# First-layer product in three f16 passes on split operands

### What is the reference?

```python
A_norm = A + jnp.eye(n, dtype=A.dtype)
deg = jnp.sum(A_norm, axis=0) + jnp.sum(A_norm, axis=1) - jnp.diagonal(A_norm)
dinv = jax.lax.rsqrt(deg)
A_hat = A_norm * dinv[:, None] * dinv[None, :]
agg = jnp.einsum('nm,bmd->bnd', A_hat, features)
x = agg.reshape(-1, d)
h = jax.nn.relu(_batchnorm(x @ W1.T + b1, g1, be1))
out = h @ W2.T + b2
out = _batchnorm(out, g2, be2)
```

### What was edited?

The weights are scaled by 16 and kept as an f16 high half and an f16 low half (what the high half leaves). The mixed rows are scaled by 16 through `ahatT`; ScalarE writes their high half in f16, and VectorE writes the f16 low half as the difference of the PSUM value and the high half. The product is the sum of high x high, low weights x high rows, and high weights x low rows. The store divides by 256.

```diff
+AGG_SCALE = 16.0
-        w1T = sb("w1T", [P, H1, P])
+        w1T = sb("w1T", [P, 2, H1 * P], F16)
-        aggT = ring[:, 2, :].rearrange("p (k n) -> p k n", n=BANK)
+        aggT = ring[:, 2, :].bitcast(F16).rearrange("p (k s n) -> p k s n", k=2, s=2)
@@ TensorE
             def aggregate(c):
                 pe.wait_ge(x_loaded[c % 4], 16 * (c // 4 + 1))
-                wait(pe, agg_copied, c - 1)
+                wait(pe, agg_lo_done, c - 1)
...
             def channels(c):
-                pe.wait_ge(agg_copied, c + 1)
+                pe.wait_ge(agg_hi_done, c + 1)
                 wait(pe, chan_stored, H1 * (c - 1))
+                acc = [ps[:, 2 + 2 * (c % 2) + h, :] for h in range(H1)]
+                hi, lo = aggT[:, c % 2, 0, :], aggT[:, c % 2, 1, :]
                 for h in range(H1):
-                    nc.tensor.matmul(ps[:, 2 + 2 * (c % 2) + h, :], w1T[:, h, :], aggT[:, c % 2, :],
-                                     start=True, stop=True).then_inc(chan_summed, 1)
+                    cols = slice(h * P, (h + 1) * P)
+                    nc.tensor.matmul(acc[h], w1T[:, 0, cols], hi, start=True, stop=False)
+                    nc.tensor.matmul(acc[h], w1T[:, 1, cols], hi, start=False, stop=False)
+                pe.wait_ge(agg_lo_done, c + 1)
+                for h in range(H1):
+                    nc.tensor.matmul(acc[h], w1T[:, 0, h * P:(h + 1) * P], lo, start=False, stop=True)\
+                        .then_inc(chan_summed, 1)
@@ ScalarE
-            def copy_agg(c):
+            def agg_hi(c):
                 act.wait_ge(agg_summed, c + 1)
                 wait(act, chan_summed, H1 * (c - 1))
-                nc.scalar.activation(aggT[:, c % 2, :], ps[:, c % 2, :], ACT.Copy).then_inc(agg_copied, 1)
+                nc.scalar.activation(aggT[:, c % 2, 0, :], ps[:, c % 2, :], ACT.Copy).then_inc(agg_hi_done, 1)
...
             def store_channels(c):
...
-                                         ACT.Identity, bias=vec[:, VB1 + h:VB1 + h + 1])\
+                                         ACT.Identity, bias=vec[:, VB1 + h:VB1 + h + 1],
+                                         scale=1.0 / (AGG_SCALE * W_SCALE))\
@@ VectorE
-            step(nc.vector.tensor_scalar(ahatT[:], ps[:, 4, 0:P], dinv, None, ALU.mult))
+            step(nc.vector.tensor_scalar(ahatT[:], ps[:, 4, 0:P], dinv, AGG_SCALE, ALU.mult, ALU.mult))
-            for h in range(H1):
-                step(nc.vector.tensor_copy(w1T[:, h, :], ps[:, 7, h * P:(h + 1) * P]))
+            link(nc.vector.tensor_scalar(w1T[:, 0, :], ps[:, 7, 0:H1 * P], W_SCALE, None, ALU.mult))
+            step(nc.vector.scalar_tensor_tensor(w1T[:, 1, :], ps[:, 7, 0:H1 * P], W_SCALE, w1T[:, 0, :],
+                                                ALU.mult, ALU.subtract))
+            def agg_lo(c):
+                dve.wait_ge(agg_hi_done, c + 1)
+                nc.vector.tensor_tensor(aggT[:, c % 2, 1, :], ps[:, c % 2, :], aggT[:, c % 2, 0, :], ALU.subtract)\
+                    .then_inc(agg_lo_done, 1)
...
             step(nc.vector.tensor_copy(vec[:], ps[:, 6, 0:P]))
+            agg_lo(0)
...
             for c in range(CHUNKS):
+                if c + 1 < CHUNKS:
+                    agg_lo(c + 1)
                 channel_stats(c)
```

More of the change, by code:

```diff
@@ L296, in resnorm_gnn_kernel @@
         x_loaded = [sem(f"x_loaded{k}") for k in range(4)]
-        agg_summed, agg_copied = sem("agg_summed"), sem("agg_copied")
+        agg_summed, agg_hi_done, agg_lo_done = sem("agg_summed"), sem("agg_hi_done"), sem("agg_lo_done")
         chan_summed, chan_stored, chan_stats = sem("chan_summed"), sem("chan_stored"), sem("chan_stats")
@@ L767, in weights_hi @@
                                      scale=W_SCALE).then_inc(w_hi_done, 1)
-            copy_agg(0)
+            agg_hi(0)
             act.wait_ge(prep_dve, VEC_STEP)
@@ L772, in _ @@
                 if c + 1 < CHUNKS:
-                    copy_agg(c + 1)
+                    agg_hi(c + 1)
                 store_channels(c)
```

### What did one profiled run look like?

The page is one execution under the profiler, slowest core; times in us unless marked ns, Lnnn a source line. Parts: engine busy times, 40 slices in busy tenths (PEclk is TensorE's granted clock), DMA queues, the critical chain, the costliest instruction groups (busy, mean ns, idle before and its releaser), DMA issues.

```text
span 794.7 us, 11383 instructions
## 1 busy us (share of the span) xinstructions
PE 754.5 (95%) x3858; PEld 421.2 (53%) x3858; DVE 656.4 (83%) x1387; ACT 538.7 (68%) x856; POOL 318.3 (40%) x282
## 2 busy tenths in 40 slices
PE   7999979968999999998999999999999999999993
PEld 5666523337777777765444444444444444554441
DVE  4555557777898898875988888899999998989998
ACT  3777768842767767755888786868666767656561
POOL 1000000017788888870000000045269775394792
PEclk9999989977999999999999999999999999999996
DMA  8333140001332332310610000001011102110012
GB/s 218 101 94 95 42 102 0 0 0 54 106 87 74 107 86 75 107 54 1 266 53 1 1 0 1 1 1 41 2 40 41 40 1 107 67 40 28 1 40 92
DMA packets 62985, 45.01 MB, mean 57 GB/s; under 512 B 1578, under 2 KB 61396, under 8 KB 61908
## 3 DMA queue, kind: packets, MB, share of 16 engines
q1 hardware_dynamic: 62932, 44.33, 18.3%
HBM read 27.55 MB, written 16.78 MB: 56 GB/s over the span
## 4 chain that ended last, share of the span: by engine, by line
PE 72%; DVE 18%; ACT 6%; issue 2%; POOL 0%; DMA 0%; DVEq 0%
PE ps L608 10%; PE ps L609 9%; PE ps L617 9%; PE ps L584 8%; PE ps L547 7%; PE ps L622 6%; PE ps L614 6%; PE ps L613 6%; PE ps L539 4%; ACT work L803 4%; DVE ln_stats L1023 3%; DVE ring L1005 2%; DVE ring L1041 2%; DVE store L1052 2%; DVE work L988 1%
## 5 line engine op out<-in xcount | busy, mean ns | idle before, releaser
L803 ACT ACTIVATE work<-ps,gate_bias 128x512 f32<-128x512 f32 (+1 forms) x449 | 280.9, 680 | 81.7 <-PE ps L622 46.6
L608 PE MATMUL ps<-store,wih 128*128 128x512 f16 (+1 forms) x449 | 169.7, 378 | 3.2 <-issue 2.3
L609 PE MATMUL ps<-store,wih 128*128 128x512 f16 (+1 forms) x449 | 169.5, 378 | 0.0
L617 PE MATMUL ps<-store,wih 128*128 128x512 f16 (+1 forms) x449 | 158.7, 378 | 0.0
L508 POOL TENSOR_TENSOR end_mv<-end_mv,minus_half 128x12 f32<-128x12 f32 (+1 forms) x16 | 31.2, 1952 | 266.5 <-DVE end_mv L1017 266.5
L499 POOL TENSOR_SCALAR ring<-ring,ln_mv 128x128 f32<-128x128 f32 x120 | 120.6, 1019 | 2.7 <-POOL ln_mv L489 2.5
L810 ACT ACTIVATE work<-store 128x512 f32<-128x512 f32 (+1 forms) x97 | 60.5, 623 | 66.6 <-DVE store L981 51.8
L988 DVE TENSOR_TENSOR work<-work 128x512 f32<-128x512 f32 (+1 forms) x129 | 88.4, 685 | 20.4 <-ACT work L810 20.2
L613 PE MATMUL ps<-store,whh 128*128 128x512 f16 (+1 forms) x248 | 93.1, 376 | 0.0
L614 PE MATMUL ps<-store,whh 128*128 128x512 f16 (+1 forms) x248 | 93.1, 376 | 0.0
L622 PE MATMUL ps<-store,whh 128*128 128x512 f16 (+1 forms) x248 | 93.0, 376 | 0.1
(11 more groups left out here) (115 smaller groups left out, 1208.5 us busy)
## 6 DMA issues: line engine op xcount, KB each, us to landing
ring<-in_x_dram SPq DMA_DIRECT2D x32, 256.0 KB, 2.7
ring<-in_x_dram SPq DMA_DIRECT2D x16, 512.0 KB, 5.1
x_scratch<-ring SPq DMA_DIRECT2D x16, 512.0 KB, 3.5
ring<-x_scratch SPq DMA_DIRECT2D x5, 1024.0 KB, 5.9
out_dram<-ring SPq DMA_DIRECT2D x5, 768.0 KB, 3.5
store<-x_scratch SPq DMA_DIRECT2D x3, 1024.0 KB, 13.0
out_dram<-store SPq DMA_DIRECT2D x3, 768.0 KB, 3.5
out_dram<-ring SPq DMA_DIRECT2D x5, 256.0 KB, 2.3
```

Source lines behind the costliest of these rows:

```text
L608: nc.tensor.matmul(acc(j), w_hi, x_hi, start=True, stop=False)
L609: nc.tensor.matmul(acc(j), w_lo, x_hi, start=False, stop=False)
L617: last = nc.tensor.matmul(acc(j), weights(wih, j)[0], x_lo, start=False, stop=u.first)
L803: nc.scalar.activation(acts[:, n % 2, gate, 0:u.cols], ps[:, gate_bank(q), 0:u.cols], ACT.Tanh if gate == G else ACT.Sigmoid, bias=gate_bi ...
```

### How fast was the old version?

| what | value |
|---|---|
| median of 3 runs | 796.74 us (796.71 to 797.73) |
| the profiled execution's own time | 796.76 us |
| its span | 794.7 us |
| TensorE matmul (PE) busy | 754.5 us, 95% |
| VectorE (DVE) busy | 656.4 us, 83% |
| ScalarE (ACT) busy | 538.7 us, 68% |
| line 547, first-layer product, PE busy | 61.0 us |
| line 539, row mixing, PE busy | 35.6 us |
| line 547 in the chain that ended last | 7% of the span |
| line 539 in the chain that ended last | 4% of the span |
| first phase: first row mixing to the end of the last statistics | 7.15 to 99.13 us |

### What did the forecast say?

The prediction took TensorE to bound the first phase, at 2.61 us a chunk falling to 2.18. Its terms, 13.8 - 1.2 - 0.7, gave about 11.9 us saved and a forecast of 784.8 us, range 782.6 to 789.0.

### Did it help?

Faster: a run takes 1.5% less time than it did.

The changed kernel takes 784.29 us (median of 4 runs, 781.06 to 785.71) against 796.73 us (4 runs, 793.37 to 797.73) of the kernel before. The ratio is 0.985 with a 95% interval of 0.9824 to 0.9875: faster by 1.25 to 1.76%. The profiled execution took 785.71 us, its span is 783.9 us.

What follows compares the result with a forecast made beforehand.

Steps and rivals of the forecast that it cites:

- The main cause: First phase, TensorE: six f16 passes take 1.29 us for the product's 1.72, 0.43 less a chunk, 13.8 us over 32 chunks.
- VectorE would stay just off the path: First phase: VectorE's 1.33 us a chunk gains a low half of about 0.67, reaching 2.0 to 2.1; TensorE still binds.
- A loss of 1.0 to 1.4 us where the LSTM weights are split: First phase: VectorE's 0.67 us more in every second chunk meets TensorE's pace; with handoff lags, 1.0 to 1.4 us lost over seven jobs.
- A wait that the sum did not have: First phase, first chunks: 0.43 us saved in each of 32 chunks, with no wait for input counted.
- The trailing end: End of first phase: both halves' sums come together, so last stores and statistics trail about 0.7 us further behind TensorE.
- The later phases stay as they are: After the first phase: no change in time, so no term in the sum.

### Why was the prediction right?

The prediction was 784.8 us with a range of 782.6 to 789.0; measured were 784.29 us, down from 796.73. The direction, the size and the main mechanism held. Three smaller terms did not, and they nearly cancelled, which was luck.

**The main cause.** In the first phase TensorE was the only full engine, at 2.61 us a chunk of four samples. Six f16 passes of 512 columns start 0.215 us apart (29.18, 29.40, ... in the changed kernel's timeline) and take 1.29 us, where the two f32 products took 1.72. The chunk fell to 2.18 us with TensorE still without a gap. That it is the passes was shown on the chip: with two more f16 passes per chunk the time went back to 796.2 us, the same as the kernel before within 0.25%, at 2.62 us a chunk; with two passes fewer it fell to 777.46 us.

**VectorE would stay just off the path.** Right in its outcome: without VectorE's low half, but with the same six passes (the third ones read the high half again), the kernel took 784.74 us, and the aggregation of the statistics, which ends the phase, began at 87.32 us as against 87.37. But VectorE's floor was mis-sized. The prediction had 2.0 to 2.1 us a chunk, from lengths and busy shares. With four passes per chunk VectorE was full and needed only 1.78 us, since its operations start 0.59 to 0.60 us apart where they don't wait, though each is 0.68 us long.

**A loss of 1.0 to 1.4 us where the LSTM weights are split (a step that failed).** The prediction let VectorE's added work there delay TensorE over seven jobs, which followed from that size. There was no such loss. A pair of chunks with one job, in PE's timeline of the changed kernel (line 564 is TensorE's part of the job):

```profile
42.07 1.06 PE L540 MATMUL ps<-ahatT,ring 128*128 128x128 f32 x8
...
46.44 0.60 PE L564 MATMUL ps<-ident,work 128*128 128x128 f32 x4
46.88 1.06 PE L540 MATMUL ps<-ahatT,ring 128*128 128x128 f32 x8
```

The pair took 4.81 us (42.07 to 46.88), and TensorE's own work in it is 2 x 2.185 + 0.44 (46.44 to 46.88) = 4.81. VectorE needs 4.17 us for the same pair, as the kernel with four passes showed where VectorE was full, so 0.64 us were left over.

**A wait that the sum did not have (the other step that failed).** The prediction counted 0.43 us for each of 32 chunks and let the first ones pass without a wait. The fifth chunk's input landed at about 19.4 us, behind the LSTM weights on the same queue. The kernel before came to it at 19.43 us and did not wait, as it had landed at 18.6; the changed one could have come at 17.76 and began at 19.45. All that the first three products had gained was lost there. About half of that wait goes back to the input landing 0.8 us later than before, for which the runs show no cause. With the fifth and sixth chunk's loads put ahead of the LSTM weights, the fifth chunk did not wait, and the aggregation began 2.44 us earlier, 1.30 of it from the wait (1.69 us became 0.39, at the seventh chunk) and the rest from an earlier start of the third chunk in that execution. The kernel took 782.37 us, but its interval overlaps that of the changed kernel, so the gain in the whole time is not shown.

**The trailing end.** The prediction let the last stores and statistics trail 0.7 us further behind TensorE. Measured were 0.38: from TensorE's last product (its end reckoned by the distance between starts, 97.52 us before and 85.34 after) to the aggregation it was 1.65 us and became 2.03. All of it lies in the last store, which began 0.20 us after that end before (97.72 us) and 0.58 us after it now (85.92), behind the store of the other half. That one had begun only 0.59 us ahead of it, less than its length of 0.69.

**The measured sum.** Nothing was gained up to the mixing of the fifth chunk. Behind it come the products of 29 chunks, as TensorE mixes one chunk ahead: 0.425 us each, 12.3. The first chunk behind the wait took 2.29 us in place of 2.185 (19.45 to 21.74), which cost 0.1, and the trailing end cost 0.4. That makes 11.8, which is what the aggregation moved, against the predicted 13.8 - 1.2 - 0.7 = 11.9. So the sum agreed by luck: a loss of 1.2 that did not come, and 0.3 too much for the end, stood in for the 1.4 that were missing, for the most part because the first three products' gain went into the wait, and the 0.1 behind it.

**The later phases stay as they are.** Nearly: from the first to the second aggregation of statistics it took 68.57 us before and 68.94 after with the same instructions, and about 0.6 us more went by the end of the span. In that phase TensorE worked 4.6 us at a granted clock of 0.50 before and 5.3 us after, and half of the difference is the 0.36 us. The same stretch took 68.24 us with no low half, where TensorE worked 3.7 us of it at 0.50, and 69.02 us with the loads put ahead, where it was 5.5 us. The instructions of this phase are the same in all of them, so this is a difference between executions. The 0.6 us were not looked into; that last part took 626.6 to 627.6 us in the six profiles.

### What carries over to other kernels?

When one engine is full and alone, count its instructions' start-to-start distances in each form and multiply; that gave the gain per chunk here to 0.01 us. For the engine that comes next, use the distance between starts where it runs without waits, not the length of a record: 1.78 us a chunk, in place of the 2.0 to 2.1 that lengths gave, is why a side job cost nothing. And a stage that gets faster asks for its inputs earlier: look at how long before its use each transfer had landed (here the fifth chunk's, 0.8 us ahead, with no idle time to warn of it) and at what stands ahead of it on its queue.

### What did the runs show of the hardware?

- Three f16 passes on halves took 0.75 of the time of one f32 product of the same shape: 0.645 against 0.86 us for 512 columns.
- Neighbouring operations on VectorE overlap at their edges: lengths of 0.68 us at start distances of 0.59 to 0.60 us. ScalarE does the same: two stores of 0.68 us have together 1.26 us.
- After TensorE's last product of the first phase (end reckoned as above, 97.52 us before, 85.34 after) the granted clock fell from 2.4 to 1.2 GHz 4.6 us later before and 2.3 us later after, as read from windows of 1 us. It came back 4.6 and 5.3 us after TensorE had begun to work again. So what a pause costs differs between executions. In six profiles TensorE worked 3.7 to 5.5 us at the lower clock, and the stretch to the next aggregation took 68.24 to 69.02 us: 66.3 us and half of that time, within 0.1 us.
- With four passes TensorE waited 2.28 us at the fifth chunk, and the granted clock fell after it, while TensorE was working (0.50 from about 20.3 to 23.7 us, two chunks in 5.28 us in place of 3.5).
- Up to 12.5 us the changed kernel's TensorE ran at half its later pace: the f16 passes started 0.42 to 0.43 us apart (11.63, 12.05, 12.48) and then 0.22. The granted clock of those windows reads 1.00. The pace is that of a granted clock of 0.50 elsewhere in the trace (f32 products whose weight loads are 0.85 us apart at 93.56 and 94.41 us, against 0.43), so the lower clock is the likely cause, but the column does not show it. The moment at which the pace doubled differed between executions, 10.3 us with the loads put ahead, 10.9 with no low half and about 13.5 with four passes, and the third chunk's mixing moved with it (12.24, 12.57 and 13.52 us).
